# Expert blocks of 128 rows instead of 256, with the next block's first layer multiplied before this block's second layer

**Profile.** The page is one execution under the profiler, slowest core; times in us unless marked ns, Lnnn a source line. Parts: engine busy times, 40 slices in busy tenths (PEclk is TensorE's granted clock), DMA queues, the critical chain, the costliest instruction groups (busy, mean ns, idle before and its releaser), DMA issues. The chain is left out here.

```text
span 3550.8 us, 54838 instructions
## 1 busy us (share of the span) xinstructions
PE 3008.0 (85%) x18111; PEld 1698.6 (48%) x18111; DVE 2094.1 (59%) x4305; ACT 1905.0 (54%) x3883; POOL 1631.3 (46%) x2840
## 2 busy tenths in 40 slices
PE   6888999898899998899998889988886079999990
PEld 3435444543544454354445435543435067777770
DVE  4877887786789678778967877765450100000006
ACT  4665767576666767666675767654441022232221
POOL 4655554673666368366636736462221511111114
PEclk9999999999999999999999999889986589999995
DMA  3004221531342142132304222242312434555524
GB/s 87 16 25 108 62 68 31 117 82 39 83 83 54 30 96 53 41 68 62 70 24 101 49 48 61 51 77 52 58 29 69 177 128 161 171 176 164 163 94 142
DMA packets 268695, 290.23 MB, mean 82 GB/s; under 512 B 32366, under 2 KB 254190, under 8 KB 268320
## 3 DMA queue, kind: packets, MB, share of 16 engines
q1 hardware_dynamic: 259904, 270.05, 30.5%
q0 software_dynamic: 6816, 17.06, 1.3%
q10 hardware_dynamic: 1728, 0.01, 0.0%
HBM read 225.70 MB, written 62.97 MB: 81 GB/s over the span
## 5 line engine op out<-in xcount | busy, mean ns | idle before, releaser
L1253 ACT ACTIVATE probs<-ps,nbias,sc 128x512 f32<-128x512 f32 x1024 | 790.8, 778 | 276.0 <-DVE nbias L1134 216.9
L1000 POOL TENSOR_SCALAR pq<-probs,rstep 128x512 f16<-128x512 f32 x1024 | 709.6, 693 | 245.4 <-PE ps L1367 161.2
L1151 DVE TENSOR_REDUCE m<-ps 128x1 f32<-128x512 f32 (+3 forms) x1024 | 561.2, 583 | 292.1 <-PE ps L1393 150.3
L1131 DVE TENSOR_REDUCE nmax<-ps 128x2 f32<-128x1024 f32 x512 | 620.9, 1213 | 93.5 <-PE ps L1359 92.8
L1390 PE MATMUL ps<-kst,qst 96*128 96x512 bf16 (+3 forms) x1024 | 328.9, 352 | 92.3 <-issue 50.6
L1893 DVE COPY to<-moe_in 128x1 uint32 x78 | 12.0, 154 | 648.1 <-PE moe_ps L1743 648.1
L1143 DVE TENSOR_SCALAR big<-ps 128x1024 bf16<-128x1024 f16 x512 | 348.2, 680 | 60.7 <-PE ps L1367 59.5
L1367 PE MATMUL ps<-id,pq 128*128 128x128 f16 x4096 | 329.7, 226 | 47.1 <-DVE big L1143 40.0
L1412 PE MATMUL ps<-qst,kst 108*128 108x512 bf16 (+3 forms) x1024 | 305.8, 352 | 66.5 <-ACT big L1272 31.2
L1367 PEld LDWEIGHTS ps<-id,pq 128*128 128x128 f16 x4096 | 261.3, 101 | 193.5 <-issue 129.1
L1272 ACT ACTIVATE big<-ps 128x512 f32<-128x512 f32 (+3 forms) x640 | 275.0, 482 | 145.1 <-PE ps L1415 93.4
(11 more groups left out here) (202 smaller groups left out, 4610.0 us busy)
## 6 DMA issues: line engine op xcount, KB each, us to landing
e_w<-in_L_xattn_e_w_dram SPq DMA_DIRECT2D x78, 1024.0 KB, 7.8
wring<-in_L_xattn_ff_w_dram SPq DMA_DIRECT2D x96, 256.0 KB, 2.8
parts<-parts_sb SPq DMA_DIRECT2D x64, 384.0 KB, 3.2
kst<-parts SPq DMA_DIRECT2D x192, 128.0 KB, 4.8
qst<-parts SPq DMA_DIRECT2D x192, 128.0 KB, 5.1
moe_in<-rows_in SPq DMA_DIRECT2D x39, 264.0 KB, 2.7
rows_in<-zero SPq DMA_DIRECT2D x19, 528.0 KB, 4.3
xn<-in_ctx_dram SPq DMA_DIRECT2D x16, 512.0 KB, 3.9
```

Of the source, the lines that this page charges most:

```text
L1000: nc.gpsimd.tensor_scalar(pq[:, u % 2, h, :], probs[:, u % 2, h, :], rstep[:, u % 2, h:h + 1], HALF_ROUND, ALU.mult, ALU.add).then_inc(SIG ...
L1131: nc.vector.tensor_reduce(nmax[:, n % 2, :], ps[:, a:a + 2, :], AX.X, ALU.max, negate=True).then_inc(SIG["M"], 1)
L1151: nc.vector.tensor_reduce(m32[:, g % 2, t, h:h + 1], bank(("A", B, s, n))[:, 0:width], AX.X, ALU.max, negate=True).then_inc(SIG["am"], 1)
L1253: nc.scalar.activation(probs[:, u % 2, h, :], ps[:, BANKS[("S", B, s, u)][h], :], ACT.Exp, bias=nbias[:, u % 2, h:h + 1], scale=sc[:, s:s ...
```

**Starting point.**

| quantity | value |
|---|---|
| median of three runs | 3555.44 us |
| the profiled execution, its time and its span | 3552.56 us, 3550.8 us |
| TensorE (PE) busy in the span | 3008.0 us, 85% |
| PE busy from 2900 to 3400 us of the span | 95.41, 96.30, 95.17, 95.41 and 97.55 us of each 100 us |
| PE instructions recorded in the same five stretches | 440, 446, 438, 440, 454 |
| granted TensorE clock there | 1.00 of full speed |
| share of the time in which the 16 DMA engines were busy there | 0.49, 0.53, 0.50, 0.53, 0.51 |
| PE busy from 3450 to 3500 us, and after | 8.40 us, then none |
| Gelu of 128x256, ScalarE | 473 ns each, 312 of them |
| loads of weights, two to a block | 78 of 1024 KB |

**Reference program.**

```python
B, S, SE, D, H, FF, E, K = (2, 512, 512, 256, 16, 1024, 8, 2)
...
def _moe(x, rw, rb, w1, b1, w2, b2):
    T = x.shape[0] * x.shape[1]
    xf = x.reshape(T, D)
    router_weights = jax.nn.softmax(xf @ rw + rb, axis=-1)
    topw, topi = jax.lax.top_k(router_weights, K)
    topw = jax.nn.softmax(topw, axis=-1)
    combine = jnp.zeros((T, E), xf.dtype).at[jnp.arange(T)[:, None], topi].add(topw)
    h = jax.nn.gelu(jnp.einsum('td,edf->etf', xf, w1) + b1[:, None, :], approximate=False)
    eo = jnp.einsum('etf,efd->etd', h, w2) + b2[:, None, :]
    out = jnp.einsum('etd,te->td', eo, combine)
    return out.reshape(x.shape)
...
x = _layernorm(x + _moe(x, router_w, router_b, e_w1, e_b1, e_w2, e_b2), ln3_g, ln3_b)
```

**Patch.** A block has 128 rows, and there are 8192 / 128 + 7 = 71 of them. The rows of a block are loaded four blocks ahead instead of two. The first layer goes through four PSUM banks instead of two, hT has two buffers, and TensorE's order becomes: first layer of block j+1, transposition of block j+2, second layer of block j. ScalarE follows the same order.

```diff
--- before.py
+++ after.py
@@ -25,12 +25,13 @@
 FT = FF // P
 NE = 8
 NTILES = NBATCH * NT
-BLOCK = 256
+BLOCK = 128
 SUB = BLOCK // P
 
 
 BLOCKS = NBATCH * N * 2 // BLOCK + NE - 1
 WSLOTS = 4
+HIDDEN_BANK = (0, 1, 3, 5)
 ROW = D + NE
 TOKENS = NBATCH * N
 ROUNDS = BLOCKS // WSLOTS - 1
@@ -1493,10 +1494,10 @@
         owner_f = sb("owner_f", [P, BLOCKS], F32)
         owner = sb("owner", [P, BLOCKS], I32)
         started = sb("started", [P, BLOCKS, NE], F32)
-        xin = sb("moe_in", [P, 2, SUB, ROW], F32)
+        xin = sb("moe_in", [P, WSLOTS, SUB, ROW], F32)
         to = sb("to", [P, 2, SUB], U32)
         bT = sb("moe_bT", [P, 2, KT, BLOCK], F32)
-        hT = sb("hT", [P, FT, BLOCK], F32)
+        hT = sb("hT", [P, 2, FT, BLOCK], F32)
         yb = sb("yb", [P, 2, SUB, D], F32)
         got = sb("got", [P, GOTS, 2, NT, D], F32)
         bn6 = sb("moe_bn6", [P, 2, NT, 6], F32)
@@ -1522,11 +1523,11 @@
         s_pf = sem("prefix_filled")
         s_sc = sem("rows_scattered")
         s_w = [sem(f"expert_loaded{i}") for i in range(WSLOTS)]
-        s_in = [sem(f"block_loaded{i}") for i in range(2)]
+        s_in = [sem(f"block_loaded{i}") for i in range(WSLOTS)]
         s_tf = sem("block_transposed")
         s_td = sem("block_T_ready")
-        hf = [sem(f"hidden_filled{i}") for i in range(2)]
-        hd = [sem(f"hidden_ready{i}") for i in range(2)]
+        hf = [sem(f"hidden_filled{i}") for i in range(len(HIDDEN_BANK))]
+        hd = [sem(f"hidden_ready{i}") for i in range(len(HIDDEN_BANK))]
         yf = sem("expert_out_filled")
         yd = sem("expert_out_ready")
         s_ys = [sem(f"block_stored{i}") for i in range(2)]
@@ -1575,7 +1576,7 @@
             for slot in range(WSLOTS):
                 load_weights(slot, slot)
             sp.wait_ge(s_sc, 16 * 2 * NTILES)
-            for slot in range(2):
+            for slot in range(WSLOTS):
                 load_block(slot, slot)
 
             def blocks(q):
@@ -1586,9 +1587,8 @@
                     sp.wait_ge(yd, SUB * j + 3 * SUB)
                     if not isinstance(j, int):
                         sp.sem_inc(s_passed, 1)
-                    if exists(j + 2):
-                        load_block(j + 2, slot % 2)
                     if exists(j + WSLOTS):
+                        load_block(j + WSLOTS, slot)
                         load_weights(j + WSLOTS, slot)
 
             with sp.Fori(0, ROUNDS) as q:
@@ -1718,29 +1718,36 @@
                                                    xin[:, slot, s, m * P:(m + 1) * P], id32[:, :])
                 last.then_inc(s_tf, 1)
 
+            def hidden(j, slot, use):
+                pe.wait_ge(s_w[slot], 32 * use + 32)
+                pe.wait_ge(s_td, j + 2)
+                banks = len(HIDDEN_BANK)
+                for f in range(FT):
+                    pe.wait_ge(hd[f % banks], j * (FT // banks) + f // banks + 1)
+                    for k in range(KT):
+                        last = nc.tensor.matmul(ps[:, HIDDEN_BANK[f % banks], 0:BLOCK], w1[:, slot, k, f * P:(f + 1) * P], bT[:, slot % 2, k, :],
+                                                start=(k == 0), stop=(k == KT - 1))
+                    last.then_inc(hf[f % banks], 1)
+
             transpose_block(0, 0, 0)
+            transpose_block(1, 1, 0)
+            hidden(0, 0, 0)
 
             def blocks(q):
                 for ws in range(WSLOTS):
                     j, slot = WSLOTS * q + ws, ws % 2
                     if not exists(j):
                         break
-                    pe.wait_ge(s_w[ws], 32 * q + 32)
-                    pe.wait_ge(s_td, j + 2)
-                    for f in range(FT):
-                        pe.wait_ge(hd[f % 2], j * (FT // 2) + f // 2 + 1)
-                        for k in range(KT):
-                            last = nc.tensor.matmul(ps[:, f % 2, 0:BLOCK], w1[:, ws, k, f * P:(f + 1) * P], bT[:, slot, k, :],
-                                                    start=(k == 0), stop=(k == KT - 1))
-                        last.then_inc(hf[f % 2], 1)
                     if exists(j + 1):
-                        transpose_block(j + 1, 1 - slot, q * (WSLOTS // 2) + (ws + 1) // 2)
-                    for i in range(2):
-                        pe.wait_ge(hd[i], j * (FT // 2) + FT // 2 + 1)
+                        hidden(j + 1, (ws + 1) % WSLOTS, q + (ws + 1) // WSLOTS)
+                    if exists(j + 2):
+                        transpose_block(j + 2, (ws + 2) % WSLOTS, q + (ws + 2) // WSLOTS)
+                    for ready in hd:
+                        pe.wait_ge(ready, (j + 1) * (FT // len(HIDDEN_BANK)) + 1)
                     pe.wait_ge(yd, SUB * j + SUB)
                     for s in range(SUB):
                         for f in range(FT):
-                            last = nc.tensor.matmul(ps[:, 2 + 2 * slot + s, 0:D], hT[:, f, s * P:(s + 1) * P], w2[:, ws, f, :],
+                            last = nc.tensor.matmul(ps[:, 2 + 2 * slot + s, 0:D], hT[:, slot, f, s * P:(s + 1) * P], w2[:, ws, f, :],
                                                     start=(f == 0), stop=(f == FT - 1))
                         last.then_inc(yf, 1)
 
@@ -1768,21 +1775,27 @@
 
             def take_transposed(j, slot):
                 act.wait_ge(s_tf, j + 1)
-                nc.scalar.activation(bT[:, slot, :, :], ps[:, 6, :].rearrange("p (k n) -> p k n", k=KT), ACT.Identity).then_inc(s_td, 1)
+                nc.scalar.activation(bT[:, slot, :, :], ps[:, 6, 0:KT * BLOCK].rearrange("p (k n) -> p k n", k=KT), ACT.Identity).then_inc(s_td, 1)
+
+            def shape_hidden(j, slot):
+                e = act.value_load(owner[0:1, bass.ds(j, 1)], min_val=0, max_val=NE - 1)
+                banks = len(HIDDEN_BANK)
+                for f in range(FT):
+                    act.wait_ge(hf[f % banks], j * (FT // banks) + f // banks + 1)
+                    nc.scalar.activation(hT[:, slot, f, :], ps[:, HIDDEN_BANK[f % banks], 0:BLOCK], ACT.Gelu,
+                                         bias=b1[:, bass.ds(e, 1), f]).then_inc(hd[f % banks], 1)
 
             take_transposed(0, 0)
+            take_transposed(1, 1)
+            shape_hidden(0, 0)
 
             def blocks(q):
                 for ws in range(WSLOTS):
-                    j, slot = WSLOTS * q + ws, ws % 2
-                    if not exists(j):
-                        break
-                    e = act.value_load(owner[0:1, bass.ds(j, 1)], min_val=0, max_val=NE - 1)
-                    for f in range(FT):
-                        act.wait_ge(hf[f % 2], j * (FT // 2) + f // 2 + 1)
-                        nc.scalar.activation(hT[:, f, :], ps[:, f % 2, 0:BLOCK], ACT.Gelu, bias=b1[:, bass.ds(e, 1), f]).then_inc(hd[f % 2], 1)
+                    j = WSLOTS * q + ws
                     if exists(j + 1):
-                        take_transposed(j + 1, 1 - slot)
+                        shape_hidden(j + 1, (ws + 1) % 2)
+                    if exists(j + 2):
+                        take_transposed(j + 2, ws % 2)
 
             with act.Fori(0, ROUNDS) as q:
                 blocks(q)
@@ -1800,9 +1813,9 @@
             dve.wait_ge(s_set, 11)
             dve.wait_ge(s_l, 80)
 
-            for i in range(2):
-                nc.vector.memset(credit[:, 4 * i:4 * i + 1], 0.0).then_inc(hd[i], 1)
-            nc.vector.memset(credit[:, 3:4], 0.0).then_inc(s_td, 1)
+            for i in range(len(HIDDEN_BANK)):
+                nc.vector.memset(credit[:, i:i + 1], 0.0).then_inc(hd[i], 1)
+            nc.vector.memset(credit[:, 6:7], 0.0).then_inc(s_td, 1)
             nc.vector.memset(credit[:, 7:8], 0.0).then_inc(yd, 2 * SUB)
             steps = [0]
 
@@ -1883,24 +1896,24 @@
             for c in range(NB):
                 dve.wait_ge(s_x[c], 16)
 
-            def take_block(q, slot):
-                j = 2 * q + slot
+            def take_block(q, ws):
+                j, slot = WSLOTS * q + ws, ws % 2
                 e = dve.value_load(owner[0:1, bass.ds(j, 1)], min_val=0, max_val=NE - 1)
-                if not isinstance(q, int) or q:
-                    dve.wait_ge(s_ys[slot], 16 * SUB * q)
+                if not isinstance(q, int) or j >= 2:
+                    dve.wait_ge(s_ys[slot], 16 * SUB * (WSLOTS // 2 * q + ws // 2))
                 for s in range(SUB):
                     dve.wait_ge(yf, SUB * j + s + 1)
-                    nc.vector.tensor_copy(to[:, slot, s:s + 1], xin[:, slot, s, :].bitcast(U32)[:, bass.ds(e + D, 1)])
+                    nc.vector.tensor_copy(to[:, slot, s:s + 1], xin[:, ws, s, :].bitcast(U32)[:, bass.ds(e + D, 1)])
                     nc.vector.tensor_tensor(yb[:, slot, s, :], ps[:, 2 + 2 * slot + s, 0:D],
                                             b2[:, bass.ds(e, 1), :].rearrange("p a n -> p (a n)"), ALU.add).then_inc(yd, 1)
 
-            for slot in range(2):
-                take_block(0, slot)
-            with dve.Fori(0, BLOCKS // 2 - 1) as q:
-                for slot in range(2):
```

(10 more changed lines are left out.)

**Predicted.** TensorE was taken to bound the expert stage: 71 blocks at 7.8 us make 554 us in place of 600, so 3555 - 600 + 554 = 3509 us, range 3480 to 3548.

**Outcome.** The kernel now needs 2.4% less time.

The changed kernel takes 3469.14 us, the median of four runs (3461.12 to 3473.28), against 3553.6 us for the kernel before: a ratio of 0.9757, 95% interval 0.9736 to 0.9778. That is about 84 us faster.

What follows compares the result with a forecast made beforehand.

Steps and rivals of the forecast that it cites:

- TensorE bounds the stage at 15.3 to 15.4 us a block, 600 us in all: Expert stage before the change: TensorE, busy over 95%, sets the pace; 39 blocks take about 600 us.
- The gaps nearly vanish: Expert stage: the 0.41 us wait for the last Gelu and 1.07 us behind a table load should nearly vanish.
- 7.6 to 7.9 us a block, I take 7.8: TensorE's time for one 128-row expert block, both layers and two transposes; 71 blocks at 7.8 us give 554 us.
- first layer, 32 instructions: Expert block's first layer on TensorE: 0.114 to 0.122 us for each of 32 instructions, 3.65 to 3.9 us.
- second layer, 16 instructions: Expert block's second layer on TensorE: keeps 0.229 us an instruction, times 16 is 3.65 us.
- two transposes: Expert block's transposes on TensorE: two at 0.15 us add 0.3 us.
- jitter from the transfers: Expert stage: nearly continuous DMA transfers may cost a little jitter; no separate size given.
- The loads of stationary data are no longer covered by a longer stream: First layer: with the stream shortened to 128 columns, 128x128 stationary loads lose cover; 0.114 to 0.122 us an instruction.
- Transfers are just under TensorE's need and may cost jitter: Expert stage: DMA needs at least 7.2 us a block, just under TensorE's need, and may cost a little jitter.
- The minimum of 7.2 us a block: Expert stage's DMA: 2.36 MB a block at about 327 GB/s when busy takes at least 7.2 us.
- The fall to 250 GB/s: Expert stage's transfers slow to some 250 GB/s: 9.4 us a block, 670 us, 3625 us in all; slower given 0.09.

**Why the prediction was right in direction and too small.**

The change made the kernel 84 us faster (3469 us against 3554). The prediction was 3509 us with a range of 3480 to 3548, so the direction held and the time lies 11 us below the range.

**Main cause.** TensorE sets the expert stage, and it now runs without a gap and over fewer padded rows. The stage went from 600.5 to 516.5 us. The parts, each measured:

- The new order alone, with blocks of 256 rows (and the two hT buffers and the earlier loading of rows that came with it, not tried apart), took 3519.3 us, 34 us less than before. It removes the waits around the last Gelu (a block went from 15.12 to 14.46 us, 26 us in 39 blocks) and seven of eight table loads of ScalarE, each of which had held TensorE up by 1.27 us.
- Going on from there to blocks of 128 rows with four banks brought another 50 us. This is the padding: 9088 rows instead of 9984, and a block of 128 rows takes 7.24 us, half of 14.46. 896 rows at 14.46 us for 256 are 51 us.
- The four banks are the condition for that. With only two, the smaller block in the new order took 3551.2 us, no better than before: TensorE waited 1.13 us in each of 71 blocks, 80 us, which eats the whole gain. The smaller block by itself, in the old order with two banks, took 3612.5 us, 59 us slower than before. The smaller block with four banks in the old order was not run. The clock has no part in the gain: from 2870 us of the span to the end of the stage the granted clock was 1.00 (2.4 GHz) before and after, and both stages began at 0.50 (1.2 GHz).

**"TensorE bounds the stage at 15.3 to 15.4 us a block, 600 us in all": right.** The ordinary block takes 15.12 us; with the table loads the stage is 600.5 us.

**"The gaps nearly vanish": right.** The 0.41 us wait and the 1.07 us behind a table load are gone. One part of the mechanism was not seen: the prediction thought ScalarE's lead would cover the table loads, but they are no longer made. The stage of the change has one, of 1.283 us; so has the kernel with only the order changed, while the one with only the block changed has 16. In the kernels with the new order a Gelu stands ahead of the loop, so its table is in place when the loop begins; that this is what drops the loads fits all six kernels but was not tried by itself. The Trainium skill, "ScalarE activation tables: per-element evaluation and per-set limits", section "Table sets in the compiler and the runtime", says that the compiler's back end "places the table loads per block". If the body of a loop is such a block of code, the load in each of the eight passes of the old order, with no other function's table loaded in between, agrees with it; the new order, with a load ahead of its loop and none in it, shows that this alone does not decide.

**"7.6 to 7.9 us a block, I take 7.8": the step that failed.** It measured 7.24 us. 71 times the difference of 0.56 us is 40 us, which is what the forecast was off by. The terms of this sum were all too large:

| term of a block | predicted | measured, start to start |
|---|---|---|
| first layer, 32 instructions | 3.65 to 3.9 us | 3.57 us (0.112 each) |
| second layer, 16 instructions | 3.65 us (0.229 each) | 3.46 us (0.216 each) |
| two transposes | 0.3 us | 0.21 us |
| jitter from the transfers | within the step from 7.6 to 7.8 us | none |

The second layer and the transposes share one fault, worth 0.28 us of the 0.56: the length of a run of instructions was divided by their number. The shown length reaches about 0.16 us beyond the start of the next work (3.73 us shown for the first layer after the change, 3.57 us to the next start). The shorter the run, the more this inflates the share of one: 20 instructions in 4.58 us gave 0.229 us, while 32 of the same kind took 7.01 us from start to start, 0.219 each. The first layer's lower price, 0.114 us each, was rightly read from start to start and came out at 0.112, which is 0.08 us a block. The other 0.20 us is the step from the sum of 7.6 us to 7.8, for a dearer first layer or jitter; no run shows either.

**"The loads of stationary data are no longer covered by a longer stream": feared more than it cost.** Instructions with 128 columns took 0.112 us each, and those with 256 columns in the kernel before 0.222 us, so half the columns cost half the time. A load's own record lasts 193 ns on average while the next follows after 112 ns, so the loads overlap each other, and they overlap the products: of 400 us in the stage of the change PE was busy for all and PEld, the loading, for 377. The Trainium skill says in "TensorE: Matmul & The Clock Gate", section "Step-by-step: what each phase is for", that the next tile's weights are loaded while this one's matmul runs; the trace agrees.

**"Transfers are just under TensorE's need and may cost jitter": wrong as a term.** The minimum of 7.2 us a block took 174 GB/s at a busy share of 0.53 to mean 327 GB/s at most. In the change the share was 0.98 at 326 GB/s and looked like the limit: 2.36 MB at 326 GB/s are just 7.24 us. But with 256 KB more to load and wait for in each block the rate rose to about 361 GB/s, the share to 1.05, and the kernel took 3465.3 us, no longer than the change. The fall to 250 GB/s, forecast as the way to slower, did not come about either: the mean was 325 GB/s from 2900 to 3300 us.

**What to carry to other kernels.**

Smaller blocks save padding only if the handover of each group stays covered: compare the time in which a buffer comes round (fill, handover, consumer, handover back) with the number of buffers times the fill, since halving the fill with only two buffers made the kernel 59 us slower in the old order and took back all of the 34 us that the new order gains. Here two banks came round in 1.27 us; TensorE fills two in 0.89 us, and so waited, and four in 1.79 us. Two changes of which one alone is slower can be right together, so price the combination and not only the parts. Read the cost of a pipelined instruction from start to start over a long run, not from a run's length divided by its count.

**What the runs showed of the hardware.**

- The DMA busy share was no measure of the distance to a limit. It read 0.98 at 325 GB/s and 1.05 at 361 GB/s with the same time of the kernel; in slices of 1.6 us the rate reached 420 GB/s. The Trainium skill, "Perfetto Trace Analysis", section "Roofline", puts the ceiling of a core's 16 DMA engines, when only one core of a pair is active, at about 435 GB/s; all rates here lie under it.
- A float32 product of 128 columns with fresh stationary data cost TensorE the same per column as one of 256: 0.112 us and 0.222 us for one of its two instructions, at a granted clock of 1.00.
- Between TensorE and ScalarE the handover through PSUM is a good part of a short group: the Gelu of 128x128 lasts 0.367 us and the fill 0.45 us, and yet in the kernels with two banks and blocks of 128 rows the pair needed 1.27 us to come round.
